# Value convolutions of a linear-attention layer moved from VectorE to GpSimd, and filling products taken out

## The edit

The three value jobs are no longer convolved by VectorE. ScalarE copies them unscaled into one of two buffers, and GpSimd makes four scaled copies in one product, adds them by pairs in a second instruction (shifted by one token) and adds the two sums in a third (shifted by two). GpSimd does this after its gated outputs and before its queries. Waits on the convolution's count become waits on the raw copy where only the bank's release is meant. VectorE's sixth multiply-add (the last of job 1) moves ahead of three scans. The four filling products of a step go. The buffer `low` is kept once, not twice.

```diff
+POOL_FROM, TAPS_STEPS = 3, TAPS - 1
...
+    def wait_convolved(self, engine, b, j):
+        if j < POOL_FROM:
+            engine.wait_ge(self.S["conv_step"], at("conv_step", b, (TAPS - 1) * (j + 1)))
+        else:
+            engine.wait_ge(self.S["pool_step"], at("pool_step", b, TAPS_STEPS * (j + 1 - POOL_FROM)))
+    def wait_free(self, engine, b, j):
+        last_vector = min(j + 1, POOL_FROM)
+        if last_vector:
+            engine.wait_ge(self.S["conv_step"], at("conv_step", b, (TAPS - 1) * last_vector))
+        if j >= POOL_FROM:
+            if b == 0:
+                self.wait_convolved(engine, b, j)
+            else:
+                engine.wait_ge(self.S["tap_ready"], at("tap_ready", b, j + 1))
+    def raw_copy(self, act, b, j):
+        x = j - POOL_FROM
+        earlier = TAPS_STEPS * (x - len(self.raw)) + 1
+        act.wait_ge(self.S["job_ready"], at("job_ready", b, self.through(j)))
+        act.wait_ge(self.S["pool_step"], at("pool_step", b, earlier) if x >= len(self.raw) else at("pool_step", b, 0))
+        self.nc.scalar.copy(self.raw[x % len(self.raw)], self.place(j)).then_inc(self.S["tap_ready"], 1)
+    def pool_conv(self, pool, b, j, chan_free):
+        x = j - POOL_FROM
+        scaled, pairs = self.scaled, self.scaled.rearrange("p (a k) t -> p a k t", k=2)
+        raw = self.raw[x % len(self.raw)].rearrange("p (o t) -> p o t", o=1)
+        pool.wait_ge(self.S["pool_step"], at("pool_step", b, TAPS_STEPS * x))
+        pool.wait_ge(self.S["tap_ready"], at("tap_ready", b, j + 1))
+        self.nc.gpsimd.tensor_tensor(scaled[:, :, 2:], raw.to_broadcast([P, TAPS, SEQ]),
+                                     self.taps[:, j, :].rearrange("p (k o) -> p k o", o=1).to_broadcast([P, TAPS, SEQ]),
+                                     ALU.mult).then_inc(self.S["pool_step"], 1)
+        pool.wait_ge(self.S["pool_step"], at("pool_step", b, TAPS_STEPS * x + 1))
+        self.nc.gpsimd.tensor_tensor(pairs[:, :, 1, 2:], pairs[:, :, 1, 2:], pairs[:, :, 0, 1:SEQ + 1], ALU.add
+                                     ).then_inc(self.S["pool_step"], 1)
+        pool.wait_ge(self.S["pool_step"], at("pool_step", b, TAPS_STEPS * x + 2))
+        chan_free(b, j)
+        self.nc.gpsimd.tensor_tensor(self.chan[:, j, :], scaled[:, TAPS - 1, 2:], scaled[:, 1, 0:SEQ], ALU.add
+                                     ).then_inc(self.S["pool_step"], 1)
...
 # Channels.job, the wait for the bank
-        if sharing:
-            pe.wait_ge(S["conv_step"], at("conv_step", b, (TAPS - 1) * 2 * (sharing[-1] + 1)))
+        for k in sharing[-1:]:
+            self.wait_free(pe, b, 2 * k + 1)
...
-        low = sb("low", [P, 2, UNITS, P])
+        low = sb("low", [P, UNITS, P])
+        raw_jobs, scaled = [sb(f"raw_job{x}", [P, SEQ]) for x in range(2)], sb("scaled", [P, TAPS, SEQ + 2])
...
 # GpSimd
+                def chan_free(c, j):
+                    if j < QK_JOBS:
+                        pool.wait_ge(S["kq_vector"], at("kq_vector", c - 1, 2))
+                        pool.wait_ge(S["kq_pool"], at("kq_pool", c - 1, 2))
+                    else:
+                        pool.wait_ge(S["vT_ready"], at("vT_ready", c - 1, 2))
...
                     run(t - 2, gated_outputs)
+                    for j in range(POOL_FROM, len(JOBS)):
+                        run(t + 1, pool_conv, j)
                     run(t + 1, queries)
...
 # VectorE, the order of a step
                     last(s, statistics, 1)
+                    run(c, convolve, 5, 6)
                     run(c, scan, 0)
                     run(c, scan, 1)
                     run(c, scan, 2)
-                    run(c, convolve, 5, 6)
...
-                    run(c, convolve, 9, 10)
...
-                    run(c, convolve, 10, 11)
...
-                    run(c, convolve, 11, 12)
...
-                    run(c, convolve, 12, 13)
...
-                    run(c, convolve, 13, 14)
...
-                    run(c, convolve, 14, 15)
...
-                    run(c, convolve, 15, 16)
...
-                    run(c, convolve, 16, 17)
...
-                    run(c, convolve, 17, 18)
...
 # ScalarE
                 def tap(c, j):
+                    if j >= POOL_FROM:
+                        channels.raw_copy(act, c, j)
+                        return
                     if j < QK_JOBS:
...
 # TensorE
-                def keep_clock(m, count):
-
-                    pe.wait_ge(S["aq_ready"], at("aq_ready", m, 5))
-                    for k in range(count):
-                        nc.tensor.matmul(ps[:, SCORE_BANKS[0], 0:P], r.ident[:], r.ident[:], start=True, stop=True)
...
 def job(c, j):
-                        pe.wait_ge(S["conv_step"], at("conv_step", c - 1, (TAPS - 1) * 4))
+                        channels.wait_free(pe, c - 1, 3)
...
 def pair_part(b, part):
-                        pe.wait_ge(S["conv_step"], at("conv_step", b + 1, CONVS))
+                        channels.wait_free(pe, b + 1, 5)
...
 # the order of a step
                     run(s, quarter_part)
-                    if inside(s) and inside(m):
-                        keep_clock(m, 4)
```

More of the change, by code:

```diff
@@ L833 @@
 PER_BATCH = {
-    "tap_ready": len(JOBS), "job_ready": len(JOBS), "conv_step": (TAPS - 1) * len(JOBS), "silu_done": len(JOBS),
+    "tap_ready": len(JOBS), "job_ready": len(JOBS), "conv_step": (TAPS - 1) * POOL_FROM, "pool_step": TAPS_STEPS * (len(JOBS) - POOL_FROM), "silu_done": len(JOBS),
     "square_ready": QK_JOBS, "a_spread": 16 * (1 + DH),
@@ L1058, with __init__ @@
 class Channels:
-    def __init__(self, nc, S, ps, banks, win, taps, chan, square, xnT):
-        self.nc, self.S, self.ps, self.banks = nc, S, ps, banks
+    def __init__(self, nc, S, ps, banks, win, taps, chan, square, xnT, raw=None, scaled=None):
+        self.nc, self.S, self.ps, self.banks, self.raw, self.scaled = nc, S, ps, banks, raw, scaled
         self.win, self.taps, self.chan, self.square, self.xnT = win, taps, chan, square, xnT
@@ L1097, in conv @@
         m = JOBS[j][1]
+        x = j - POOL_FROM
         if k == 1:
             dve.wait_ge(self.S["tap_ready"], at("tap_ready", b, self.through(j)))
-        else:
-            dve.wait_ge(self.S["conv_step"], at("conv_step", b, q))
-        self.nc.vector.scalar_tensor_tensor(self.chan[0:m, j, k:], self.place(j)[:, 0:SEQ - k],
+        elif x < 0:
+            dve.wait_ge(self.S["conv_step"], at("conv_step", b, q))
+        else:
+            dve.wait_ge(self.S["pool_step"], at("pool_step", b, TAPS_STEPS * x + k - 1))
+        ins = self.nc.vector.scalar_tensor_tensor(self.chan[0:m, j, k:], self.place(j)[:, 0:SEQ - k],
                                             self.taps[0:m, j, TAPS - 1 - k:TAPS - k], self.chan[0:m, j, k:],
-                                            ALU.mult, ALU.add).then_inc(self.S["conv_step"], 1)
+                                            ALU.mult, ALU.add)
+        if x < 0:
+            ins.then_inc(self.S["conv_step"], 1)
+        else:
+            ins.then_inc(self.S["pool_step"], 1)
     def silu(self, act, b, j):
         m = JOBS[j][1]
-        act.wait_ge(self.S["conv_step"], at("conv_step", b, (TAPS - 1) * (j + 1)))
+        self.wait_convolved(act, b, j)
         self.nc.scalar.activation(self.chan[0:m, j, :], self.chan[0:m, j, :], ACT.Silu
@@ L1708, in _ @@
                         if e == 5:
-                            pe.wait_ge(kept.S["conv_step"], (TAPS - 1) * 4)
+                            channels.wait_free(pe, 0, 3)
                             early.turn(pe, ps[:, TURN, :], r.ident, 0)
@@ L2205, in delta @@
         PARTS_AT = (0, EARLY_TILES, EARLY_TILES + GROUP_TILES, TILES)
-        channels = Channels(nc, S, ps, JOB_BANKS, win, taps, chan, square, xnT)
+        channels = Channels(nc, S, ps, JOB_BANKS, win, taps, chan, square, xnT, [x[:] for x in raw_jobs], scaled[:])
         pairs = Pairs(nc, ctx, r, n, rt, S, ps,
@@ L2332, in gated_outputs, with pool_conv @@
                                             ).then_inc(S["o_done"], 1)
+                def chan_free(c, j):
+                    if j < QK_JOBS:
+                        pool.wait_ge(S["kq_vector"], at("kq_vector", c - 1, 2))
+                        pool.wait_ge(S["kq_pool"], at("kq_pool", c - 1, 2))
+                    else:
+                        pool.wait_ge(S["vT_ready"], at("vT_ready", c - 1, 2))
+                def pool_conv(c, j):
+                    channels.pool_conv(pool, c, j, chan_free)
+                nc.gpsimd.memset(scaled[:, :, 0:2], 0.0).then_inc(zeroed, 1)
                 nc.gpsimd.memset(kq[:], 0.0).then_inc(zeroed, 1)
@@ L2341, in _ @@
                 rt.mark_rows(pool)
-                pool.wait_ge(zeroed, 2)
+                pool.wait_ge(zeroed, 3)
                 queries(0)
@@ L2533, in _ @@
                 scan(0, 1)
-                dve.wait_ge(zeroed, 2)
+                dve.wait_ge(zeroed, 3)
                 keys(0)
@@ L2719, in copy_low @@
                     act.wait_ge(S["lT_ready"], at("lT_ready", m, p + 1))
```

(16 more changed lines are left out.)

## The program it belongs to

```python
def short_conv(x, w):                      # w: [channels, 4]
    K = w.shape[1]
    xp = jnp.pad(x, ((0, 0), (K - 1, 0), (0, 0)))
    y = sum((xp[:, i:i + x.shape[1], :] * w[:, i] for i in range(K)))
    return jax.nn.silu(y)

def _step(S, xs):                          # gated delta rule, one token
    qt, kt, vt, gt, bt = xs
    S = S * jnp.exp(gt)[..., None, None]
    pred = jnp.einsum('bhk,bhkv->bhv', kt, S)
    delta = (vt - pred) * bt[..., None]
    S = S + jnp.einsum('bhk,bhv->bhkv', kt, delta)
    return (S, jnp.einsum('bhk,bhkv->bhv', qt, S))

q = l2norm(short_conv(hidden_states @ Wq, conv_wq)) * dk ** (-0.5)   # 6 heads of 32
k = l2norm(short_conv(hidden_states @ Wk, conv_wk))
v = short_conv(hidden_states @ Wv, conv_wv)                          # 6 heads of 64
beta = jax.nn.sigmoid(hidden_states @ Wb)
g = -jnp.exp(A_log) * jax.nn.softplus(hidden_states @ Wa + dt_bias)
o = gated_delta_rule(q, k, v, g, beta)
o = o * jax.lax.rsqrt(jnp.mean(o * o, -1, keepdims=True) + EPS) * norm_weight
return (o * jax.nn.silu(hidden_states @ Wg)).reshape(b, t, VALUE_DIM) @ Wo

# the whole
x = x + attention(layernorm(x));  x = x + experts(layernorm(x))
x = x + linear_attention(layernorm(x));  x = x + pooled_routed_ffn(layernorm(x))
```

## The kernel as it stood

| | us |
|---|---|
| median of 3 runs | 1155.38 (1154.66 to 1156.15) |
| profiled execution, its own time | 1155.83 |
| profiled execution, span | 1154.1 |
| third stage, in the span | 757 to 1154.1 |

### Its profile

How to read it: one execution, slowest core, us unless ns; L and a number is a source line. 1 busy time by engine, 2 the same in 40 slices (tenths; PEclk the granted TensorE clock), 3 DMA queues, 4 the chain that set the end, 5 groups by cost and what they waited for, 6 DMA issues and landing times. The chain is left out here.

```text
span 1154.1 us, 27294 instructions
## 1 busy us (share of the span) xinstructions
PE 1108.1 (96%) x10254; PEld 952.5 (83%) x10254; DVE 847.6 (73%) x2559; ACT 660.7 (57%) x1735; POOL 209.7 (18%) x246
## 2 busy tenths in 40 slices
PE   7999999999999998999999999989899999998898
PEld 6799899889989998788888889866767777777787
DVE  6888468757856785767777764798978988888454
ACT  5755555555555553554334443457848977876552
POOL 0422222232223221441000000031022012210110
PEclk9999999999999999999999999978869999998899
DMA  9100000000000003001000000020010011000323
GB/s 295 63 14 1 2 1 1 1 1 1 2 1 1 1 1 115 24 1 29 1 1 1 1 1 1 32 60 32 2 35 32 3 34 33 34 2 3 104 69 105
DMA packets 26721, 32.95 MB, mean 29 GB/s; under 512 B 4976, under 2 KB 21984, under 8 KB 26592
## 3 DMA queue, kind: packets, MB, share of 16 engines
q1 hardware_dynamic: 26592, 31.22, 8.8%
HBM read 29.04 MB, written 2.17 MB: 27 GB/s over the span
## 5 line engine op out<-in xcount | busy, mean ns | idle before, releaser
L1607 PE MATMUL b_ps<-ln_high,b_high 128*128 128x512 f32 x256 | 101.4, 396 | 1.0 <-ACT gate_up_raw L1520 1.0
L727 PE MATMUL a_ps<-a_wo_high,a_oT 128*128 128x256 f32 x512 | 101.2, 282 | 0.1
L1607 PE MATMUL b_ps<-ln_low,b_high 128*128 128x512 f32 x256 | 100.6, 393 | 0.0
L1607 PE MATMUL b_ps<-ln_high,b_low 128*128 128x512 f32 x256 | 100.3, 392 | 0.0
L343 DVE TENSOR_TENSOR a_ps<-a_ps,causal 128x256 f32<-128x256 f32 x128 | 54.6, 427 | 61.3 <-PE a_ps L674 61.3
L326 POOL TENSOR_TENSOR a_probs<-a_probs,a_inv 128x256 f32<-128x256 f32 x64 | 40.2, 628 | 323.0 <-DVE a_inv L368 323.0
L1641 PE MATMUL b_ps<-b_wd_high,b_mid 128*128 128x256 f32 x512 | 97.8, 286 | 0.0
L1520 ACT ACTIVATE gate_up_raw<-b_ps 128x512 f32<-128x512 f32 x64 | 37.5, 597 | 93.2 <-PE b_ps L1607 93.0
L1405 DVE TENSOR_TENSOR gate_up_raw<-gate_up_raw,b_ps 128x512 f32<-128x512 f32 x64 | 42.9, 685 | 60.1 <-ACT gate_up_raw L1520 33.8
L534 ACT CAST a_oT<-a_ps 128x512 fp32r<-128x512 f32 x64 | 37.5, 587 | 85.1 <-PE a_ps L705 85.0
L727 PEld LDWEIGHTS a_ps<-a_wo_high,a_oT 128*128 128x128 f32 x512 | 82.5, 188 | 2.3 <-issue 0.2
(11 more groups left out here) (445 smaller groups left out, 3208.8 us busy)
## 6 DMA issues: line engine op xcount, KB each, us to landing
gate_up_raw<-a_scratch SPq DMA_DIRECT2D x8, 768.0 KB, 3.8
gate_up_raw<-in_D_main SPq DMA_DIRECT2D x8, 304.5 KB
x<-in_hidden SPq DMA_DIRECT2D x4, 512.0 KB, 11.2
a_raw<-in_A_q SPq DMA_DIRECT2D x4, 512.0 KB, 8.5
gate_up_raw<-in_A_o SPq DMA_DIRECT2D x1, 2048.0 KB, 13.8
gate_up_raw<-in_B_g SPq DMA_DIRECT2D x2, 1024.0 KB, 8.2
gate_up_raw<-in_B_u SPq DMA_DIRECT2D x1, 2048.0 KB, 8.5
out<-x SPq DMA_DIRECT2D x8, 256.0 KB, 2.9
```

Source lines behind the costliest of these rows:

```text
L727: mm = nc.tensor.matmul(ps[:, out_bank(job), 0:HID], opart, wpart, start=(k == 0 and j == 0), stop=(k == QUARTER - 1 and j == len(passes) ...
L1607: mm = nc.tensor.matmul(ps[:, bank, :], wpart, xpart, start=(j == 0), stop=(j == len(passes) - 1))
```

## Forecast, written ahead of the run

The third stage was taken as limited in turn by TensorE and VectorE, from 870 us mostly by TensorE at full clock. Savings of 3.6 + 2.0 + 1.2 = 6.8 us; forecast 1148.5 us, range 1137 to 1161.

## Measured

The kernel now needs 1.2% more time.

| | us |
|---|---|
| before, median of 4 runs | 1155.77 (1154.66 to 1160.45) |
| after, median of 4 runs | 1170.44 (1168.01 to 1176.38) |
| ratio, 95% interval | 1.0123 (1.0094 to 1.0152) |
| span of the profiled execution, before and after | 1154.1 and 1169.9 |

The account below looks back on a forecast made before the run.

Parts of the forecast that it names:

- should stay hidden: GpSimd in third-stage steps: convolution adds 4.2 us a job, 12.7 a step; queries end near 886.5 us, scores start at 888.3.
- The value multiply-adds of the second step: Third stage, second step: all nine value convolutions on VectorE stand in the chain, 0.39 us each; about 3.6 us go.
- The filling products: TensorE, third stage: removal gives 2.0 us in the third step, 0.2 us each in six later steps, 1.2 us.
- The slower way that was named: Without fillers the clock grant falls in six later steps: 15 us lost against 6.8 gained, about 1163 us; slower 0.22.
- The opposite that was named: Second step's VectorE stretch shorter, so the clock's fall at 843 us may not come; up to 9 us more saved.

## Review

### Why the prediction was wrong

The prediction said 1148.5 us (1137 to 1161) and "faster"; it became 1170.44 us, slower by 1.23% (0.94% to 1.52%).

**Main cause.** The change made GpSimd compute the value convolution, by three instructions a job that read SBUF, and VectorE's instructions with two SBUF inputs wait while these run. VectorE got 29 us of such waiting (its time over the shortest instruction of each shape rose from 4.4 to 33.4 us between 758 and 1055 us) for 25 us of multiply-adds given away, and the waits fell mostly on the column products of the triangular inverse, where each waits for the one before. VectorE's share of the chain of waits rose from 7% to 12% of the span. Without GpSimd's convolution the ratio to the kernel before was 0.998 instead of 1.012, a difference of some 17 us. With fills of nearly the same length in its place, which write but don't read, it was 1.000. With the same GpSimd load put into the kernel before, with results nobody uses and nothing else changed but the buffer `low` kept once, that kernel took 1193.1 us, 2.7% more than before.

**The step that failed** was that GpSimd, with the convolution added, "should stay hidden". It was judged by its queue alone. That part was right: 4.2 us a job were forecast, and the three instructions took 1.93 + 1.15 + 0.73 = 3.8 us; the queries were forecast to end 1.8 us ahead of the scores and ended 2.9 us ahead. But an engine that waits for nobody can still hold up another through memory. The trace of before had a hint on either side. VectorE's late products (`cb_aq`) kept their 0.68 us beside GpSimd's gated output, and they have an input in PSUM, so they were no evidence for the column products. One column product of 192 elements took 0.68 us instead of 0.49 where it met GpSimd's query product (at 1030.27 us), and the forecast put nothing on it.

The Trainium skill, "SBUF — State Buffer", section "Who interferes with whom", says that a VectorE instruction with two SBUF inputs contends with a GpSimd instruction that reads SBUF and not with one that only writes it; the same page of the Trainium skill, section "Summary: rules for kernel authors", adds that the second one to issue fully blocks until the first has finished. The traces agree: a column product of 0.20 us became 1.39 us under a reading product and ended with it, stayed at 0.20 us where GpSimd filled instead, and multiply-adds with a PSUM input kept 0.47 us beside either.

**The value multiply-adds of the second step**, forecast to give 3.6 us, cost about what the forecast said, but the changed kernel did not get them back. With GpSimd's convolution left out and the fillers in, the kernel was at 0.996 of before (0.993 to 0.999), about 4.6 us faster, and that step's stretch of the chain was 2.6 us shorter (33.9 instead of 36.5 us). In the changed kernel the same stretch was 42.1 us, 5.6 us longer than before: three instructions of VectorE's logarithms alone waited 3.1 us for GpSimd there, column products and scans waited too, and one group of TensorE's products ran at half clock.

**The filling products**, forecast to give 3.2 us when removed, gave nothing. Taken out of the kernel before, they left it at 1.0025 (0.9992 to 1.0057), so a gain of 3.2 us (0.997) is excluded. In that run's profile seven of forty 4 us stretches between 880 and 1040 us had a reduced clock, where the kernel before had none, but from 757 to 1054 us the clock averaged 0.90 in both. The step that failed was to price the fillers at what they cost, taking the clock as given; that the clock took the gain back is likely but not shown. In three pairs of kernels that differ in the fillers alone, the side without them was the slower by 0.2 to 0.4%; no pair alone is clear of its uncertainty.

**The slower way that was named**, a fall of the clock in six steps to 1163 us, had its sign and little else. The clock did fall in some steps, but the changed kernel with the four filling products a step put back was still at 1.008 (1.005 to 1.011) of before; by the middles of the two ratios about a third of the loss goes with the fillers, and their intervals overlap. The opposite that was named, that the long fall at 843 us might not come, did happen in the changed kernel's profile: it was 6 to 7 us long instead of 20, with another of the same length at 871 us. The third step, in which most of it lies, was 2.8 us shorter than before; the two steps ahead of it had been 6.4 us longer.

What stays open is how the waiting of 29 us becomes a loss of 17 us, since part of it falls where TensorE is the limit. Counted at the start of GpSimd's decayed-key product (`cb_kqg`) of each step, the changed kernel's profile was 1.7 us behind that of before in the first, 8.2 us in the third, 5.4 us in the fourth and 14.3 us in the eighth. The sixth multiply-add ahead of the scans and the single buffer `low` were not tried alone; both are in the kernel without GpSimd's convolution, which was at 0.998, so neither makes the loss by itself.

### What to carry to other kernels

Before moving elementwise work from VectorE to GpSimd, list what VectorE runs at that moment and count its inputs: instructions with two SBUF inputs wait for the rest of any GpSimd instruction that reads and started first, even if they are themselves 0.2 us long. Long GpSimd instructions belong beside VectorE work that reads PSUM, or beside reductions and shuffles, and not beside a serial chain of short products. Fillers that are meant to hold the clock are priced together with the clock, by taking them out alone, not by their own duration.

### What the runs showed of the hardware

A VectorE product of 24 elements per partition took 0.20 us alone and up to 1.50 us under a GpSimd product of 1024 elements; one of 144 took 0.38 and 2.08 us. A scan of 256 elements with two SBUF inputs waits in the same way: 0.68 us alone, up to 1.30 us in the changed kernel and up to 2.35 us with the unused GpSimd load beside the kernel before. Stream shuffles (0.22 to 0.38 us by size), reductions, and instructions with a PSUM input did not wait: none was more than 0.05 us longer. GpSimd's fills of 1024 elements, 0.95 us each, stretched no column product. They are not harmless to everything: at the start of the third stage of every profile VectorE copies 64 elements six times out of SBUF, and these copies ended only when GpSimd's fill did. With the unused load, three that started from 760.55 to 760.74 us all ended at 761.36 to 761.42 us, behind a fill that ended at 761.31 us, and took 0.68 to 0.81 us, where the shortest took 0.23 us.

GpSimd's product of 1024 elements per partition with both operands broadcast took 1.89 us, 1.85 ns an element, less than the 2.4 ns that its product of 768 without broadcast gave (1.81 us).

TensorE's granted clock fell to its lower level (0.5 of full, 1.2 GHz) in steady steps after stretches in which TensorE was still busy for 2.8 to 3.3 of 4 us (2.82 us from 938 us in the changed kernel, 3.29 us from 888 us in the kernel before without fillers). The kernel before, with its fillers, kept the full clock after 2.89 of 4 us from 932 us; the busy time of such a stretch alone does not say whether the clock falls.
